# Fetching the last chunk of embedding rows by 128 one-row transfers from SyncE in a recommendation tower

## The diff under test

SyncE, once it has issued its weight loads, loads for each partition p the last column's row number into a register and issues a transfer of that one row of the table, 256 bytes, into partition p of a new tile rows_l. GpSimd leaves the last chunk (number 103, counted from 0) out. The last quarter's transposes wait for the other gathers and for all 128 one-row transfers; the second of them reads rows_l.

```diff
--- before.py
+++ after.py
@@ -143,6 +143,7 @@
         eps = sb("eps", [P, 1])
         bd = sb("bd", [P, NCOL * PR])
         rows = sb("rows", [P, CPT, D])
+        rows_l = sb("rows_l", [P, D])
         rowsT = sb("rowsT", [P, 2, 2, P])
         sqa = sb("sqa", [P, 2, 4, P])
         va = sb("va", [P, 2, 4])
@@ -206,6 +207,7 @@
         w2_in = sem("w2_in")
         idx_done = sem("idx_done")
         gathered = [sem(f"gathered{k}") for k in range(QPT)]
+        fetched = sem("fetched")
         zeroed = sem("zeroed")
         prep = sem("prep")
         ws_done = sem("ws_done")
@@ -316,6 +318,11 @@
                 if k == 4:
                     sp.dma_start(w2s[:, :, :], w2).then_inc(w2_in, 16)
 
+            sp.wait_ge(idx_done, 1)
+            for p in range(P):
+                row = sp.value_load(idx[p:p + 1, NT * CPT - 1:NT * CPT], min_val=0, max_val=sum(VOCAB) - 1)
+                sp.dma_start(rows_l[p:p + 1, :], table[bass.ds(row, 1), :]).then_inc(fetched, 16)
+
             sp.wait_ge(y_done, NT)
             sp.dma_start(out.rearrange("b o -> o b"), ys[:, :]).then_inc(y_out, 16)
             sp.wait_ge(y_out, 16)
@@ -329,6 +336,8 @@
                         pool.wait_ge(tr_done, QPT * (t - 1) + k + 1)
                     for c in CHUNKS[k % QPB]:
                         j = CPB * (k // QPB) + c
+                        if CPT * t + j == NT * CPT - 1:
+                            continue
                         pool.indirect_dma_start(
                             rows[:, j, :], None, table,
                             bass.IndirectOffsetOnAxis(ap=idx[:, CPT * t + j:CPT * t + j + 1], axis=0),
@@ -338,12 +347,17 @@
         def _(pe):
             def transposes(n):
                 t, k = divmod(n, QPT)
-                pe.wait_ge(gathered[k], (t + 1) * (16 * len(CHUNKS[k % QPB])))
+                pe.wait_ge(gathered[k], 16 * ((t + 1) * len(CHUNKS[k % QPB]) - (n == NQ - 1)))
+                if n == NQ - 1:
+                    pe.wait_ge(fetched, 16 * P)
                 if n >= 1:
                     pe.wait_ge(trE_done, n)
                 ch = [CPB * (k // QPB) + c for c in CHUNKS[k % QPB]]
                 for u in range(2):
                     two = len(ch) > 2 * u + 1
+                    if n == NQ - 1 and u == 1:
+                        last = pe.transpose(p_tr[0:D, u, :], rows_l[:, :], ident)
+                        continue
                     src = rows[:, ch[2 * u]:ch[2 * u] + (2 if two else 1), :].rearrange("p c d -> p (c d)")
                     last = pe.transpose(p_tr[0:D * (2 if two else 1), u, :], src, ident)
                 last.then_inc(tr_done, 1)
```

## What the kernel has to compute

```python
# B = 512 samples, 26 embedding tables of 1,000 to 125,000 rows of 64 floats
e = stack([tbl_f[ids[:, f]] for f in range(26)], axis=1)     # 512 x 26 x 64: 13,312 rows gathered
x = layer_norm(r_dense_t @ Wd.T, gd, bd)                     # 512 x 128
y = layer_norm(einsum('bnd,ed->bne', e, Ws), gs, bs)         # 512 x 26 x 128
y = layer_norm(einsum('bne,pn->bep', y, Wsi), gsi, bsi)      # 512 x 128 x 32
T = concatenate([x[:, None, :], swapaxes(y, 1, 2)], axis=1)  # 512 x 33 x 128
Z = einsum('bnd,bmd->bnm', T, T)                             # Gram matrix of each sample
out = layer_norm(Z[:, TRIL_I, TRIL_J] @ Wl.T, gl, bl)        # 528 -> 512, the first 384 kept
h = concatenate([out_masked, r_dense_t], axis=1)
h = maximum(h @ W_top1 + b_top1, 0)
h = maximum(h @ W_top2 + b_top2, 0)
return h @ W_top3                                            # 512 x 1
```

## Baseline

| | value |
|---|---|
| median of three runs | 176.91 us |
| profiled execution | 176.26 us, span 174.5 us |
| TensorE matmul busy (PE) | 153.1 us, 88% of the span |
| TensorE weight load busy (PEld) | 131.5 us, 75% |
| VectorE busy (DVE) | 128.7 us, 74% |
| ScalarE busy (ACT) | 117.0 us, 67% |
| GpSimd busy (POOL) | 102.3 us, 59%, of it 102.1 us in 104 gathers |
| granted TensorE clock, mean | 0.98 |
| chain that ended last | PE 64%, ACT 10%, POOL 9%, issue 8%, DVE 5%, DMA 3% |

### Its profile

How to read it: one execution, slowest core, us unless ns; L and a number is a source line. 1 busy time by engine, 2 the same in 40 slices (tenths; PEclk the granted TensorE clock), 3 DMA queues, 4 the chain that set the end, 5 groups by cost and what they waited for, 6 DMA issues and landing times.

```text
span 174.5 us, 5203 instructions
## 1 busy us (share of the span) xinstructions
PE 153.1 (88%) x1986; PEld 131.5 (75%) x1986; DVE 128.7 (74%) x340; ACT 117.0 (67%) x376; POOL 102.3 (59%) x108
## 2 busy tenths in 40 slices
PE   0798887999976977969999999999999999985984
PEld 0365677775655666769999989999999899964962
DVE  2775795566654689996698997879899788985162
ACT  3005665467677799978679797987989787652321
POOL 2777777777777777777777777777777300000000
PEclk9999997599999999999999999999999999999999
DMA  5765524111111111111111111111111000000000
GB/s 202 278 187 165 152 81 144 29 24 34 24 30 27 30 26 30 29 23 30 28 30 26 26 30 29 26 31 24 32 28 31 20 0 4 0 4 0 0 4 0
DMA packets 5370, 8.36 MB, mean 48 GB/s; under 512 B 1889, under 2 KB 2017, under 8 KB 5346
## 3 DMA queue, kind: packets, MB, share of 16 engines
q0 software_dynamic: 3328, 3.41, 8.9%
q1 hardware_dynamic: 2018, 4.62, 7.7%
HBM read 8.02 MB, written 0.00 MB: 46 GB/s over the span
## 4 chain that ended last, share of the span: by engine, by line
PE 64%; ACT 10%; POOL 9%; issue 8%; DVE 5%; DMA 3%; ACTq 0%; DVEq 0%
PE p_yb L379 15%; PE p_m L436 11%; PE p_ya L359 11%; POOL rows L332 9%; PE p_s L393 6%; PE p_m L409 5%; PE p_m L450 4%; PE p_tr L348 4%; PE p_m L536 3%; PE p_m L527 3%; ACT sqb L596 2%; ACT ya L612 2%; DMA rows<-in_table,idx 2%; PE p_m L422 1%; DMA ids_sb<-in_ids 1%
## 5 line engine op out<-in xcount | busy, mean ns | idle before, releaser
L332 POOL DMA_INDIRECT rows<-in_table,idx x104 | 102.1, 982 | 34.3 <-issue 30.5
L379 PEld LDWEIGHTS p_yb<-bd,ya 128*128 128x128 f32 x256 | 39.5, 196 | 7.2 <-issue 4.1
L379 PE MATMUL p_yb<-bd,ya 128*128 128x192 f32 (+4 forms) x256 | 42.3, 310 | 2.1 <-ACT ya L612 2.1
L612 ACT ACTIVATE ya<-p_ya,ra 128x128 f32<-128x128 f32 x104 | 30.0, 363 | 6.1 <-DVE ra L771 5.9
L359 PE MATMUL p_ya<-par,rowsT 128*128 128x128 f32 x208 | 30.2, 285 | 0.8 <-ACT rowsT L581 0.8
L779 DVE SCALAR_TENSOR_TENSOR yb<-p_yb,par,bw 128x512 f32<-128x512 f32 x32 | 22.2, 695 | 8.6 <-PE p_yb L379 8.5
L359 PEld LDWEIGHTS p_ya<-par,rowsT 128*128 128x128 f32 x208 | 26.8, 197 | 2.0 <-ACT rowsT L581 1.4
L589 ACT ACTIVATE sqa<-p_ya 128x384 f32<-128x384 f32 (+1 forms) x32 | 16.7, 522 | 7.7 <-PE p_ya L359 7.5
L803 DVE TENSOR_TENSOR tt<-yb,rb 128x512 f32<-128x512 f32 x32 | 21.8, 680 | 0.0
L787 DVE TENSOR_REDUCE vb<-sqb 128x16 f32<-128x512 f32 x32 | 21.7, 678 | 0.1
L436 PE MATMUL p_m<-zT,wl 128*128 128x128 f32 x160 | 19.8, 277 | 1.9 <-DVE wl L923 1.6
(11 more groups left out here) (96 smaller groups left out, 187.0 us busy)
## 6 DMA issues: line engine op xcount, KB each, us to landing
rows<-in_table,idx POOLq DMA_INDIRECT x104, 2.4
w1s<-in_w SPq DMA_DIRECT2D x5, 256.0 KB, 4.1
wl<-in_wlin SPq DMA_DIRECT2D x5, 256.0 KB, 2.7
par<-in_params SPq DMA_DIRECT2D x1, 691.0 KB, 4.1
dense_sb<-in_dense SPq DMA_DIRECT2D x1, 640.0 KB, 5.5
w2s<-in_w SPq DMA_DIRECT2D x1, 512.0 KB, 3.5
ids_sb<-in_ids SPq DMA_DIRECT2D x1, 104.0 KB, 2.0
out_y<-ys SPq DMA_DIRECT2D x1, 2.0 KB
```

The source lines that it names most:

```text
L332: pool.indirect_dma_start(rows[:, j, :], None, table, bass.IndirectOffsetOnAxis(ap=idx[:, CPT * t + j:CPT * t + j + 1], axis=0),).then_inc ...
L379: last = pe.matmul(p_yb[k % 2][:, a - lo:b - lo, :], ya[:, kk % 4, i, :], bd[:, r:r + (b - a) * PR], start=(c == parts[0]), stop=(c == par ...
L612: last = act.activation(ya[:, k % 4, i, :], p_ya[k % 2][:, i, :], ACT.Copy, scale=ra[:, k % 2, i:i + 1])
```

## Timing with the edit

The kernel now needs 30.2% more time.

The change makes the kernel slower: 229.81 us (median of four runs, 228.99 to 230.53) against 176.91 us. The ratio is 1.3023, with a 95% interval of 1.2924 to 1.3123. The profiled execution took 228.99 us (176.26 before), its span 227.2 us (174.5 before), so the profile has 52.7 us more. A ratio is not the quotient of the two medians beside it, as it leaves out runs whose granted clock was disturbed, while the medians hold every run.

What follows compares the result with a forecast made beforehand. TensorE bounds the kernel; SyncE's 128 rows at 1.25 us make 160 us, so the last lands at 27.7 + 160 + 2 = 190 us, 48 us late: 176.9 + 48 = 225 us, range 198 to 262 us.

Steps and rivals of the forecast that it cites:

- taking a gather off GpSimd gains nothing: Last quarter's gathers: the last lands about 138.3 us, some 3 us before TensorE's transposes; removing one (1.3 us) gains nil.
- a row at 1.25 us: SyncE's serial list: load, address arithmetic and issue together take 1.25 us for each row, 160 us for all 128.
- break-even of 0.87 us: SyncE's list: 112 us available for 128 rows before the last transposes at 141.55 us, so 0.87 us for each.
- 0.45 us for the issue: SyncE's one-row transfers: each issue takes about 0.45 us, read from three w1s issues between 9.5 and 10.4 us.
- 0.8 us for load and address: SyncE's lookup of each row: 0.6 us or more for the load from SBUF, plus 0.2 us for the address.
- the last row 2 us to land: End of SyncE's list: about 2 us for the last landing, as ids_sb shows, so the last row lands at 190 us.
- The shift of 48 us: TensorE's last transposes: TensorE works in order, so all behind them moves by 48 us, from 176.9 to 225 us.
- way to the other side: SyncE's lookups: load and address under 0.4 us a row, fetches hide, time stays 176.9 us; chance within 0.2%: 0.05.

## Afterwards

### Why the prediction was right in its direction and size, and which terms were off

**Main cause.** SyncE's list of 128 lookups and one-row transfers lasts from 27.8 to about 190.3 us, and the last tile can't be transposed before its last row lands. TensorE, which began those transposes at 141.55 us before the change, began them at 191.26 us after it: 49.7 of the 52.7 us by which the profiled execution grew. The other 3.0 us are TensorE's lower granted clock behind the wait. A shorter list shows the main cause: with 80 of the rows looked up and the other 48 brought by one transfer of fixed rows, the list was over near 130 us and the kernel took 177.77 us beside 176.99 us for the kernel before, ratio 0.9969 (0.9915 to 1.0023). With all 128 transfers but constant addresses the list was over at 66 us and the kernel took 178.38 us beside 177.23 us, ratio 1.0021 (0.9959 to 1.0083).

**The prediction said that taking a gather off GpSimd gains nothing: held, as far as the traces go.** In the profile after, the last gather whose landing TensorE waits for, at 135.97 us, belongs to the quarter before the last. TensorE then has 4.6 us of other work, until 140.55 us, before it needs the last quarter's chunks. The last gather was issued at 136.0 us and landed about 2.4 us later. A third for that quarter, 1.25 us behind (0.94 us busy and 0.3 us of issue, which the prediction rounded to 1.3), would have landed near 139.7 us, still in time. With 80 rows looked up TensorE had no wait for a gather between 30 and 150 us, and neither had the kernel before. The times alone are not that sharp: a gain of up to 0.9% lies inside one of the two intervals.

**The prediction put a row at 1.25 us, against a break-even of 0.87 us: the sum held, by luck, as two errors nearly cancel.** Measured is 1.27 us. The prediction took 0.45 us for the issue, read from three w1s issues in a row; one-row issues with constant addresses follow each other every 0.30 us. It took 0.8 us for load and address, the load estimated from a wait of another kind; measured is 0.97 us (1.27 less 0.30), of which 0.49 us are the load itself, 0.24 us the register arithmetic, the bounds check and the move, and the rest mostly gaps between the instructions. A reader who takes the parts of the sum elsewhere would price a lookup too low and a plain transfer too high. The load from SBUF into a register stands in the trace as TENSOR_LOAD, with 486 ns in the median, 469 to 603 ns. The Trainium skill (DMA: Bandwidth & Descriptors, Latency and other measured facts) gives a tensor_load a floor of about 600 ns. The trace is below it, and the measurement decides.

**The prediction gave the last row 2 us to land: too long.** It was read from the load of the ids, a transfer of 104 KB. A 256-byte row landed 1.21 us after its issue, in the profile of the change with 430 added transposes on TensorE, whose chain names this transfer. With 1.27 us for a row and 1.2 us for the landing the sum gives 27.8 + 162.6 + 1.2 = 191.6 us, where 190 us was forecast and 191.26 us measured.

**The prediction moved all that is behind the transposes by the same amount: the step that missed a term.** The shift of 48 us was added to the old time as though the rest ran as before. The rest was longer by 3.0 us in the first profile of the change and 1.8 us in a second. In the wait TensorE's granted clock fell to 0.50, that is 1.2 GHz, and stayed there for 3 to 6 us of work behind it: in the first profile the three groups of matmuls behind the transposes took 1.71, 2.08 and 1.33 us in place of 0.89, 1.07 and 0.70. With 450 added transposes of the identity filling the wait, the clock stayed at 1.00 and the stretch from the last tile's transposes to its linear layer was 18.64 us, just what it was before the change (21.66 us and 20.45 us in the two profiles of the change). The Trainium skill (TensorE: Matmul & The Clock Gate, What's actually happening) says that the throttled clock is the default and that activity releases it. The trace agrees: 0.50 in the wait of 50.71 us, and 1.00 again some 6 us after TensorE went on.

With this term the prediction's 225 us would have been 227 to 228 us. The rest of the measured 229.81 us is mostly the start of the transposes, which came 49.7 us later and not 48.

**The prediction's way to the other side was that load and address cost less than 0.4 us for a row, so that the transfers hide behind other work: it did not come.** They cost 0.97 us.

### What to carry to other kernels

Before work goes from a saturated-looking engine to an idle one, ask whether the idle one can do it within the time until it is needed: here 112 us for 128 items, 0.87 us each, against 1.27 us that a looked-up one-row transfer costs. One indirect gather does the same 128 rows in 0.94 us of GpSimd and 0.3 us of issue, so in time of the engine that issues it a serial list of single rows (162 us) is some 130 times as dear. When a wait of tens of microseconds is forecast for TensorE, add a term for its clock behind the wait, here 1.8 to 3.0 us.

### What the runs showed of the hardware that was not expected

- One-row transfers of 256 bytes with constant addresses issue from SyncE every 0.30 us; with the row number loaded from SBUF every 1.27 us. The gaps between the instructions of a lookup are 0.03 to 0.05 us each.
- The clock can fall once work has started again: with 430 extra transposes of the identity placed ahead of the wait for the rows TensorE had been idle for about 2.5 us, the granted clock was still 1.00 when it restarted at 191.6 us, and it was 0.50 from 193 to 196 us, with TensorE busy all the time. The kernel before shows it behind a shorter pause: idle from 26 to 27 us and 0.58 busy from 27 to 28 us, all at 1.00, then 0.50 from 29 to 34 us with TensorE busy all the time. The profile of the change has a pause there too (0.80 of 2 us busy from 26 to 28 us) and kept 1.00.
- A wait on many small transfers can stand in the chain as "issue" (50.71 us here), without the queue behind it. With 430 extra transposes, where TensorE's wait was 2.5 us, the chain did go through SyncE's lookups. That kernel also has the wait for the rows behind the other waits of the transposes, so which of the two made the difference isn't shown.
